# Second attention's scores: two products over 128 rows each, or over 64 rows each

### What does this kernel compute?

```python
q = (src @ Wq.T).reshape(B, S, H, hd)          # B 16, S 65, H 8, hd 16
k = (src @ Wk.T).reshape(B, S, H, hd)
v = (src @ Wv.T).reshape(B, S, H, hd)
q = _rope(q, cos, sin)
k = _rope(k, cos, sin)
scores = jnp.einsum('bqhd,bkhd->bhqk', q, k) * scale
attn = jax.nn.softmax(scores, axis=-1)
ctx = jnp.einsum('bhqk,bkhd->bqhd', attn, v).reshape(B, S, D)
attn_out = ctx @ Wo.T
```

### What was edited?

The scores' product of heads 0 to 3 reads rows 0 to 63 of `qb` and `km` alone, that of heads 4 to 7 rows 64 to 127. The rows that a product no longer reads are those in which its keys are zero. What GpSimd writes, the banks, the semaphores and the order of the work are unchanged.

```diff
             def at_scores(i, u):
                 pe.wait_ge(sem("at_operands"), i * 2 + 2)
                 for b in range(2):
-                    last = pe.matmul(B[0:SEQ, 2 * u + b, 0:4 * SEQ], qb[:, u, :],
-                                     km[:, u, 4 * b:4 * b + 4, :].rearrange("p h n -> p (h n)"), start=True, stop=True)
+                    r = slice(4 * b * HD, 4 * (b + 1) * HD)
+                    last = pe.matmul(B[0:SEQ, 2 * u + b, 0:4 * SEQ], qb[r, u, :],
+                                     km[r, u, 4 * b:4 * b + 4, :].rearrange("p h n -> p (h n)"), start=True, stop=True)
                 last.then_inc(sem("at_scores"), 1)
```

### What does the profiler show before the change?

One profiled execution on the slowest core, in us unless ns is written; L12 is line 12 of the kernel. 1 busy time (PEld: TensorE's weight loads), 2 busy tenths in 40 slices (PEclk: granted clock), 3 DMA queues, 4 the chain that ended last, 5 costly groups with the idle time before them and its releaser, 6 DMA issues.

```text
span 551.6 us, 9976 instructions
## 1 busy us (share of the span) xinstructions
PE 392.5 (71%) x2913; PEld 337.2 (61%) x2913; DVE 382.8 (69%) x2211; ACT 272.8 (49%) x673; POOL 116.7 (21%) x146
## 2 busy tenths in 40 slices
PE   3879998996034847575757545579899889868674
PEld 2768786896024645555555535477788776848564
DVE  4974355639899999999999996523577442664343
ACT  4244425747247566656566646821454453344343
POOL 0100000010101313131313131200745000025664
PEclk9999979959555767575757565659999799987898
DMA  8700000000000000000000000012000000032220
GB/s 269 269 2 2 1 0 1 1 2 1 1 1 2 1 2 1 1 0 0 0 0 0 0 1 1 1 59 94 1 0 0 1 1 1 2 88 59 56 52 17
DMA packets 8028, 13.65 MB, mean 25 GB/s; under 512 B 2798, under 2 KB 5802, under 8 KB 7609
## 3 DMA queue, kind: packets, MB, share of 16 engines
q1 hardware_dynamic: 6713, 10.58, 5.7%
q0 software_dynamic: 1280, 2.64, 1.9%
HBM read 11.61 MB, written 2.11 MB: 25 GB/s over the span
## 4 chain that ended last, share of the span: by engine, by line
DVE 43%; PE 37%; ACT 7%; issue 6%; DMA 3%; another core or an unknown queue 1%; DVEq 1%; POOL 1%; SPq 0%; POOLq 0%; ACTq 0%
PE PS L391 7%; DVE arena L1631 5%; DVE pk_iu L1645 4%; DVE pk_iu L1630 4%; DVE pk_raw L1638 3%; DVE arena L1671 3%; PE PS L1277 3%; DVE pk_raw L1622 3%; PE PS L1156 2%; PE PS L1263 2%; ACT arena L766 2%; DVE pk_cc L1694 2%; DVE arena L1679 2%; PE PS L1418 2%; PE PS L1032 2%
## 5 line engine op out<-in xcount | busy, mean ns | idle before, releaser
L1156 PE MATMUL PS<-arena 128*128 128x48 bf16 x520 | 54.3, 284 | 66.1 <-ACT arena L770 66.1
L1156 PEld LDWEIGHTS PS<-arena 128*128 128x128 bf16 x520 | 52.6, 150 | 69.5 <-ACT arena L770 69.3
L1170 PE MATMUL PS<-wg,in_up 128*128 128x128 f32 (+1 forms) x192 | 46.3, 412 | 9.9 <-POOL wg L535 9.8
L1170 PEld LDWEIGHTS PS<-wg,in_up 128*128 128x128 f32 x192 | 40.3, 234 | 16.4 <-POOL wg L535 13.3
L766 ACT ACTIVATE arena<-eb,in_cols 128x256 bf16<-128x256 bf16 (+1 forms) x112 | 45.9, 498 | 2.4 <-DVE eb L1663 2.4
L391 PE MATMUL PS<-inv,in_back 128*128 128x130 f32 x288 | 38.1, 288 | 7.1 <-DVE inv L443 3.7
L391 PEld LDWEIGHTS PS<-inv,in_back 128*128 128x128 f32 x288 | 35.1, 197 | 9.6 <-DVE inv L443 4.7
L770 ACT ACTIVATE arena<-arena 128x256 bf16<-128x256 bf16 (+1 forms) x112 | 35.5, 404 | 0.3
L1109 PE MATMUL PS<-kbd,qt 128*128 128x256 f32 x64 | 28.2, 616 | 9.9 <-ACT qt L673 9.9
L596 POOL DMA_INDIRECT arena<-scratch_dram,jfrom x16 | 17.7, 1105 | 70.5 <-DVE gparts L1984 66.0
L519 POOL TENSOR_TENSOR pk_wn<-pk_wu,pk_wr 128x256 f32<-128x256 f32 x8 | 5.0, 620 | 126.8 <-DVE pk_wr L1750 112.3
(11 more groups left out here) (295 smaller groups left out, 993.9 us busy)
## 6 DMA issues: line engine op xcount, KB each, us to landing
in_mw<-in_mw_dram SPq DMA_DIRECT2D x1, 2576.0 KB
arena<-in_mw_dram SPq DMA_DIRECT2D x1, 2048.0 KB, 9.0
arena<-in_pat_dram SPq DMA_DIRECT2D x1, 1024.0 KB, 5.9
scratch_dram<-arena SPq DMA_DIRECT2D x2, 416.0 KB
arena<-in_tokw_dram SPq DMA_DIRECT2D x1, 512.0 KB, 4.0
in_w<-in_w_dram SPq DMA_DIRECT2D x2, 256.0 KB, 4.0
in_uvw<-in_uvw_dram SPq DMA_DIRECT2D x1, 320.0 KB
in_qkv<-in_qkv_dram SPq DMA_DIRECT2D x1, 320.0 KB, 3.5
```

Of the source, the lines that this page charges most:

```text
L1156: last = pe.matmul(B[:, 4 + g // (n // 4), at:at + 48], bt(n)[:, k, :, :, g].rearrange("p j b -> p (j b)"), aw(n)[:, :, :, k, :].rearrange ...
L1170: last = pe.matmul(B[:, bank, 0:QUAD * n], L["up"][:, a, :], wg[:, :, 0:n, a, q], start=(a == 0 and q == 0), stop=(a == EA - 1 and q == PA ...
```

### What were the times without the change?

| what | value |
|---|---|
| median of 3 runs | 555.92 us |
| the profiled execution's own time | 553.44 us |
| its span in the profile | 551.6 us |
| TensorE busy, matmuls | 392.5 us (71%) |
| VectorE busy | 382.8 us (69%) |
| ScalarE busy | 272.8 us (49%) |
| GpSimd busy | 116.7 us (21%) |
| share of L1263, the scores, in the chain that ended last | 3% |
| share of L1277, the contexts, in that chain | 3% |

### What was expected?

The prediction took TensorE's chain, 2.46 us an image, to bound the attention loop. From 555.9 us, 16 x 0.22 to 0.27 = 3.5 to 4.3 us off, less about 0.7 us for switching, gave 552.8 us, 8 in 10 between 551.4 and 555.9.

### Faster or slower?

The edit cost 3.4% of the run time.

The changed kernel takes 573.67 us (median of 10 runs, 569.38 to 577.82) against 555.33 us for the kernel before (median of 10, 551.12 to 578.44). The ratio is 1.0341, 95% interval 1.0300 to 1.0383: slower by 3.4%. Of 27 executions of the kernel before, over all sessions, 10 took 575 to 580 us, and later 3 of 8 of the kernel with a full product added took 580 to 584 us, at a mean granted clock of 0.74 to 0.76 like the changed kernel's (the others have 0.78 to 0.80); the ratios, and the time given for the kernel with the added product, leave them out, and no profile shows whether the same fall of the clock is their cause.

What follows compares the result with a forecast made beforehand.

Steps and rivals of the forecast that it cites:

- TensorE sets the pace of the loop: Attention loop: TensorE's waits run gapless from image to image: turns 0.51, scores 0.88, context turn 0.06, contexts 1.01, together 2.46 us.
- The two products may run side by side: Scores' products in the attention loop: on different rows and banks they overlap, taking 0.66 to 0.44 us instead of 0.88 us.
- 0.22 to 0.27 us an image come off the path: Attention loop: at most 0.27 us saved an image, limited by ScalarE's copy; 0.22 us if three of four units are left.
- the slack of 0.27 us: Turns' end to contexts' start: 0.94 us now, against 0.67 us for ScalarE's copy with handing over.
- Switching costs about 0.7 us in all: Attention loop: switching the array between whole and half rows twice an image; about 0.7 us taken off the gain in all.
- An image gets 0.1 us longer: Rival, attention loop: each switch empties the array and halves overlap little, giving 557.5 us; chance of slower 0.11.
- 3.5 to 4.3 us were hoped for: Attention loop: best total gain, 16 images' scores on the chain times 0.22 to 0.27 us, before the switching cost.

### Why was the prediction wrong?

The prediction was 552.8 us, with 0.72 for faster; the kernel became 3.4% slower. The main cause, shown: in the attention loop TensorE's granted clock fell from 1.00 (2.4 GHz) to 0.50 (1.2 GHz), and an image took 4.00 us instead of 2.46 us. That is 22.5 us more from the first turns to the output projection. What brought it down is that half of the array's work on the scores is gone, here by using half of its rows: with a redundant full-row product put back into every image, the clock was 1.00 in the loop again and the kernel took 554.9 us.

- **"TensorE sets the pace of the loop" held** at half clock, and that is why the clock cost so much: turns, scores and contexts all stretch with it. The unchanged turns went from 0.51 to 0.96 us. At the full clock ScalarE's copy binds as well, as the third point says.

- **"The two products may run side by side" held.** At the full clock the pair took 0.59 us instead of 0.88 us, within the 0.44 to 0.66 us forecast; at half clock 1.06 us against the 1.92 us of a run in which both products read the same 64 rows.

- **"0.22 to 0.27 us an image come off the path" failed.** With the idle stretch ahead of the loop filled by four extra products, the changed kernel held the full clock for some 7 us, and there an image took 2.47 us against 2.48 us. The forecast rested on two sizes. It let 0.94 us pass from the turns' end to the contexts' start, read from the chain of waits, and it gave the copy 0.60 us and its handing over 0.07 us. In the timeline of the kernel before the contexts start at 413.10 us, 0.78 us behind the turns' end (411.80 + 0.52 = 412.32 us), and the handing over takes 0.18 us: 0.04 us to the copy's start and 0.14 us from its end (412.36 + 0.60 = 412.96 us) to the contexts. With the scores of heads 4 to 7 left out the same 0.14 us stand between the copy and the contexts, where no scores can be in the way. So the path turns, copy, contexts was already as long as the one through the scores, and the slack of 0.27 us was nearly nothing. With half of the scores' products left out altogether, an image still took 2.5 us while the clock was full. The chain also holds the scores of 15 images, and not of all 16.

- **"Switching costs about 0.7 us in all" was sized too small.** In the changed kernel with the full product added, that product took 0.58 us behind the half-row pair, against 0.44 us as its share of before: 0.14 us an image, or 2.2 us over 16. In the changed loop at full clock the turn of the context behind the pair shows 0.21 us in the chain against 0.06 us. The Trainium skill, in "TensorEngine Tiling (Array Packing)", Key Properties, says that changing the tiling mode drains the engine; these 0.14 us would fit it. Whether they are that drain or lost overlap of weight loads, no run separates.

- **"An image gets 0.1 us longer" as the strongest way to slower failed as well.** The granted clock isn't in the prediction at all. It treated 1.00 in the loop as given, though the page of the kernel before shows it at 0.5 to 0.7 for most of the product-key stage, in its row of the granted clock. What holds it up in the loop should have been asked.

What brings the clock down was told apart by six runs. It isn't the half-row form or the switching: with one redundant full-row product added to the changed kernel the profile has the clock at 1.00 through the loop, and the time came back to 554.9 us (ratio 1.0057). It isn't the lack of busy time: with both half-row products on the same 64 rows, and the idle stretch ahead of the loop filled, TensorE was busy without a break, with as many products and columns as before, and the clock fell all the same (581.5 us). It isn't the longer idle stretch ahead of the loop: with that filled the clock of the changed kernel held 1.00 for some 7 us and then fell (574.1 us). And it isn't a matter of half rows only: the kernel before with one of its two full-row products left out fell without the filling (571.4 us) and with it (568.4 us). What the falling kernels share is that the scores' work of the array, rows times columns times streamed elements, is half of before's; what the two share whose profile holds 1.00 is that it is all there. The rows that the change takes out hold only zeros of the keys, and with them in place the clock was 1.00.

The Trainium skill, in "TensorE: Matmul & The Clock Gate", Part 1, says that the gate follows how busy the engine has recently been. In the sense in which a profile shows busy time this case differs: 24.00 us busy of 24.00 at a clock of 0.50 in the changed kernel, and a fall in a run without idle time. How the chip weighs rows, columns and kinds of product stays open; no run here measures that, and none tried to find how much work is just enough.

### What carries over to other kernels?

Before shortening or narrowing TensorE's work in a loop at full clock, ask what keeps the clock up there: here, halving the rows of the scores' products halved the clock of all the products around them, and cost 22.5 us where 3.5 to 4.3 us were hoped for. Read the slack of a second path from instructions' own start and end times in the timeline, not from the pieces of the chain of waits, which show only the path that won. If the slack is nearly nothing, as it was here, a cheaper product in that place brings nothing and can only lose.

### What did the runs show of the hardware that was not expected?

- A loop in which TensorE is busy all the time can run at half clock and stay there: 24.00 us busy of 24.00 at a granted clock of 0.50. In the changed kernel it came back to 1.00 only behind the loop, at about 461.5 us (0.62 between 460 and 462 us), 4 us into dense products over 128 rows and columns.
- Redundant full-row work can pay: the changed kernel with 0.58 us an image of useless product took 554.9 us, without it 573.7 us.
- Two half-row float32 products side by side took 0.59 us at full clock, and 1.02 us when both read the same rows, where two full-row ones took 0.88 us: half-row products in line are no cheaper than full ones, and were 0.14 us dearer as a pair.
